# First attention of a two-layer network: the second parts of queries, keys and norms one slot later on VectorE

## The edit

In the loop of VectorE a preparing step of the values stays in its slot. A step of queries, keys or norms is no longer taken in slot n after the maxima of unit n, but in slot n + 1 after the maxima of unit n + 1. (Steps of x, which `prepare` of VectorE leaves alone, do nothing in either place.) The programs of TensorE, ScalarE, GpSimd and the DMA queues are as before, and so are all waits.

```diff
@@ -879,7 +879,10 @@
                     weigh(n)
                     maxima(n)
                 step = ratio_prep_at(n, halves)
-                if step:
+                if step and step[2][0] == "v":
+                    prepare(*step)
+                step = ratio_prep_at(n - 1, halves) if n else None
+                if step and step[2][0] != "v":
                     prepare(*step)
                 if half % 2 == 0 and at in R_XN_AT and half // 2 + 1 < B:
                     normal(half // 2 + 1, R_XN_AT.index(at))
```

## What the kernel has to compute

```python
x = x + _L0_attn_ref(_layernorm(x), w_qkv, b_qkv, w_out, b_out)   # then a low-rank layer,
...                                                               # a second attention, a ternary layer
def _L0_attn_ref(x, w_qkv, b_qkv, w_out, b_out):
    qkv = x @ w_qkv + b_qkv
    q, k, v = jnp.split(qkv, 3, axis=-1)          # each to (row, head, token, 16)
    dot = jnp.einsum('bhid,bhjd->bhij', q, k)
    q_norm_sq = jnp.sum(q * q, axis=-1, keepdims=True)
    k_norm_sq = jnp.sum(k * k, axis=-1, keepdims=True)
    vals = q_norm_sq + k_norm_sq.transpose(0, 1, 3, 2)
    scores = dot * dot / (vals - 2.0 * dot + 1e-06)
    scores = scores + causal_mask
    attn = jax.nn.softmax(scores, axis=-1)
    out = jnp.einsum('bhij,bhjd->bhid', attn, v)
    return out.transpose(0, 2, 1, 3).reshape(Bq, Lq, E) @ w_out + b_out
```

## Where the time went without the edit

| | |
|---|---|
| three runs, median | 2664.49 us |
| profiled execution | 2662.7 us, span 2660.9 us |
| mean granted clock of TensorE | 0.986 of full |
| busy over the span: TensorE, VectorE, ScalarE, GpSimd | 95%, 80%, 75%, 64% |
| `weigh` L798, VectorE, 640 times | 682 ns each |
| `maxima` L808, VectorE, 1024 instructions for 640 units | 490 ns each |
| subtraction of the maxima L923, GpSimd, 1024 times | 728 ns each, idle before 318.3 us |
| dots and denominators L199, TensorE | idle before 33.6 us, of it 17.5 us for the maxima |

### One profiled run, no edit

The page is one execution under the profiler, slowest core; times in us unless marked ns, Lnnn a source line. Parts: engine busy times, 40 slices in busy tenths (PEclk is TensorE's granted clock), DMA queues, the critical chain, the costliest instruction groups (busy, mean ns, idle before and its releaser), DMA issues. The chain is left out here.

```text
span 2660.9 us, 73392 instructions
## 1 busy us (share of the span) xinstructions
PE 2514.8 (95%) x26276; PEld 1807.2 (68%) x26276; DVE 2135.9 (80%) x6793; ACT 2003.7 (75%) x3679; POOL 1693.0 (64%) x3088
## 2 busy tenths in 40 slices
PE   5999999999999999999879999999999999989998
PEld 3677777777777777777523336777777776768887
DVE  5999999999989999998674667888888888746665
ACT  4998999998899998998624447766676667657776
POOL 3767667667667767767451227777776777756555
PEclk8999999999999999999989999999999999999999
DMA  4334234334234434425100126566566556400001
GB/s 124 64 67 83 56 67 84 72 58 84 62 60 84 79 57 78 73 48 86 36 8 1 36 51 115 96 104 106 93 102 104 103 97 98 71 2 25 33 33 40
DMA packets 110378, 182.09 MB, mean 68 GB/s; under 512 B 27008, under 2 KB 96384, under 8 KB 97920
## 3 DMA queue, kind: packets, MB, share of 16 engines
q1 hardware_dynamic: 106176, 175.82, 35.5%
q10 hardware_dynamic: 3840, 1.58, 0.3%
HBM read 116.25 MB, written 60.29 MB: 66 GB/s over the span
## 5 line engine op out<-in xcount | busy, mean ns | idle before, releaser
L923 POOL TENSOR_TENSOR ratio_scores<-ratio_scores,ratio_max_cols 128x512 f32<-128x512 f32 (+3 forms) x1024 | 727.7, 728 | 318.3 <-DVE ratio_max_cols L808 312.5
L199 PE MATMUL bank<-ratio_k_stack,ratio_q_stack 102*128 102x512 bf16 (+7 forms) x2048 | 506.0, 303 | 33.6 <-DVE ratio_max_cols L808 17.5
L1483 DVE CUSTOM_DVE_ANT_0 zeroed_unused<-bank,zeroed_drop 128x512 bf16<-128x512 f32 (+3 forms) x1024 | 439.7, 484 | 107.3 <-PE bank L199 107.2
L808 DVE CUSTOM_DVE_ANT_0 ratio_scores<-bank,ratio_scores 128x512 f32<-128x512 f32 (+3 forms) x1024 | 472.5, 490 | 22.2
L1365 ACT ACTIVATE arena<-bank 128x512 f32<-128x512 f32 x640 | 370.3, 593 | 150.8 <-PE bank L1258 149.4
L657 ACT ACTIVATE ratio_prob<-bank 128x512 f32<-128x512 f32 x640 | 378.7, 592 | 104.9 <-PE bank L555 102.4
L798 DVE TENSOR_TENSOR ratio_scores<-bank,ratio_inverse 128x512 f32<-128x512 f32 x640 | 436.2, 682 | 16.8 <-PE bank L199 9.6
L552 PE MATMUL bank<-const_f_sb,ratio_scores 128*128 128x128 f32 x2560 | 410.0, 274 | 0.9 <-ACT ratio_prob L657 0.9
L646 ACT ACTIVATE ratio_inverse<-bank 128x512 f32<-128x512 f32 x640 | 381.1, 596 | 12.5 <-PE bank L202 12.5
L650 ACT ACTIVATE ratio_inverse<-ratio_inverse 128x1024 f32<-128x1024 f32 x320 | 338.7, 1058 | 10.1
L1617 POOL TENSOR_SCALAR_AFFINE_SELECT arena<-arena 128x256 f32<-128x256 f32 (+1 forms) x640 | 229.1, 364 | 163.7 <-ACT arena L1365 159.8
(11 more groups left out here) (219 smaller groups left out, 4973.6 us busy)
## 6 DMA issues: line engine op xcount, KB each, us to landing
ratio_q_stack<-ratio_parts_q SPq DMA_DIRECT2D x186, 128.0 KB
ratio_k_stack<-ratio_parts_k SPq DMA_DIRECT2D x186, 128.0 KB
zeroed_q_stack<-zeroed_parts_q SPq DMA_DIRECT2D x186, 128.0 KB, 4.4
zeroed_k_stack<-zeroed_parts_k SPq DMA_DIRECT2D x186, 128.0 KB, 7.5
ratio_parts_q<-arena SPq DMA_DIRECT2D x96, 128.0 KB
ratio_parts_k<-arena SPq DMA_DIRECT2D x96, 128.0 KB
zeroed_parts_q<-shared_parts SPq DMA_DIRECT2D x96, 128.0 KB
zeroed_parts_k<-shared_parts SPq DMA_DIRECT2D x96, 128.0 KB
```

Source lines behind the costliest of these rows:

```text
L199: i = e.matmul(bank[:, off:off + w], qs[0:rows, s, hh, ib * P:(ib + 1) * P], ks[0:rows, s, hh, 0:w], start=(k == 0), stop=mask is None, sk ...
L808: i = e.tensor_tensor_reduce(seg, dot_banks[n % 2][:, at], seg, 1.0, 0.0, ALU.mult, ALU.max, mx[:, pair % M_BUFS, c:c + 1])
L923: i = e.tensor_tensor(seg, seg, mx[:, pair % M_BUFS, c:c + 1].to_broadcast([P, w]), ALU.subtract)
L1483: i = e.tensor_tensor_reduce(unused[:, n % 2, at], bank[:, at], drop[:, L - (ib + 1) * P:L], 1.0, 0.0, ALU.add, ALU.max, mx[:, pair % FOLD ...
```

## Measured

New time over old: 0.9962, so close to no change.

The kernel takes 2655.67 us after the change (median of seven runs, 2651.86 to 2659.53), and 2666.9 us before it (seven runs, 2660.02 to 2671.99). The ratio is 0.9962, with a 95% interval of 0.9947 to 0.9976, so about 10 us are gained (6 to 14), less than half of what was forecast. The two profiled executions have spans of 2660.9 and 2650.0 us.

What follows compares the result with a forecast made beforehand. In the first attention VectorE and TensorE were taken to bound each other through the two dot banks. Of 58 us of VectorE idle time (62 steps at 0.93 us), about 40%, 24 us, would be won: 2640 us, range 2618 to 2666.

Steps and rivals of the forecast that it cites:

- VectorE's waits for ScalarE's squares: First attention, before rests of queries or keys: 62 steps at 0.93 us, 58 us idle, fillable with the next unit.
- The sign: Whole kernel: faster by over 0.2% was given a chance of 0.74.
- the dots wait 74.8 us in 900 us for the maxima: First attention: dots wait 74.8 us for maxima, so VectorE's queue is what ends last there most often.
- about 40% of these 58 us, 24 us: First attention, steps of queries and keys: about 40% of 58 us idle time won, 24 us.
- the wait for dots in one step of the queries, 0.3 us: In the step shown VectorE would idle 0.3 us until the dots come, so 1.1 of 1.43 us go.
- half of each gap: VectorE's gaps before rests: half of each turns into the wait for dots or for a projection.
- the projection of keys would come 0.5 us later: TensorE, first attention: key projection waits for the later rest of the queries, coming some 0.5 us later.
- the norms would lose as much: TensorE, first attention: matmuls of the norms likewise come some 0.5 us later.
- TensorE's 45 us of idle time cap the gain: First attention: TensorE, busy 1115 of 1160 us, has only 45 us idle to give back, capping the gain.
- The rival in the prediction: TensorE, 96% busy, is the true limit; 62 delayed matmul groups at 0.5 us, about 2680 us; slower's chance 0.13.
- only as far as GpSimd: GpSimd takes the third part later and subtracts maxima late, but turning lags six units, which absorbs it.

## Afterwards

### Why the prediction was wrong

The main cause of the small gain: VectorE came to the next unit early, but that unit's dots stood in TensorE's queue behind the projection. Each of the rows of 40 slots lost 3.85 us of VectorE's waits for ScalarE and got 3.36 us of waits for TensorE in return, 2.41 of them at the six units that VectorE now weighs early. With the dots moved ahead of the projection on TensorE, and nothing else changed, the kernel took 2643.83 us instead of 2655.67 us (0.9925 and 0.9962 of the time before), and VectorE's wait for dots fell from 52.9 to 17.2 us. The same move took away the key projection's wait for the later rest of the queries (12.0 to 1.1 us), so what was lost is shown for these two waits together and not for each.

- **That VectorE's waits for ScalarE's squares could be filled: right.** The prediction counted 58 us of them in the first attention; 4.3 us were left, all in the start. The sign was right: 0.9962 of the time before, about 10 us faster.
- **That the dots wait 74.8 us in 900 us for the maxima, so that VectorE's queue is what ends last there: read too high.** These are waits of the weight loads, which can pass while earlier matmuls still run. The matmuls themselves waited 8.8 us there, and 5.6 us after the change.
- **That about 40% of these 58 us, 24 us, would be won: wrong, and this is the step that failed.** A row of 40 slots became 0.52 us shorter of 3.85 us taken away, 13%; over 15 rows that is under 8 us. The prediction had subtracted the wait for dots in one step of the queries, 0.3 us, and that step measured 0.36 us. It then took "half of each gap" for all steps, though only the two gaps of the queries are long: 1.47 and 1.44 us in the two halves of a row. Those of the keys were 0.15 and 0.58 us, those of the norms 0.20 us and none, while the new wait in each of the six steps was 0.36 to 0.42 us. An average gap of 0.93 us hid that. Of what was won in these steps, 0.56 us a row then went to a wait for the values' projections and 0.39 us to the wait behind the output projection, told below.
- **That the projection of keys would come 0.5 us later, and that the norms would lose as much: half right.** The distance between the two projections grew from 4.13 to 4.46 us, and it is now a plain sum: projection, dots of the next unit, weighing, maxima, rest. TensorE's idle time before the projections rose from 9.3 to 20.6 us, while before the dots and denominators it fell from 30.7 to 19.1 us. The matmuls of the norms gained only 0.9 us of idle time. The delay does cost: with the rests of the queries back in their own slot and only keys and norms later, it went away (12.0 to 1.0 us), and the rows in which nothing waited for the norms' transfer took 78.12 us, against 78.43 with the queries later too and 78.94 before.
- **That TensorE's 45 us of idle time cap the gain: misleading.** They didn't shrink at all (46 us after), because waits were exchanged on TensorE too. The rival in the prediction, that the time goes up to 2680 us because TensorE at 96% busy is the true limit, is refuted by the time itself. TensorE's load did hide a part of the gain, though. With the mask's 1024 matmuls left out, the reordering again brought 10 us (2645.92 to 2636.24 us), but its rows became 1.36 us shorter instead of 0.51 wherever nothing waited for the norms' transfer, and that wait rose from 1.7 to 13.7 us.
- **Not seen: the transfer behind the norms.** The prediction followed the later parts only as far as GpSimd. The parts of the norms are then sent by DMA and have to lie in the stacks when the next half begins. TensorE waited for this 0.9 us before the change and 2.9 us after it. With keys and norms alone later it waited 10.0 us, and the kernel took 2665.72 us, 0.9998 of the time before, although the rows without this wait are 0.8 us shorter than before.
- **Not seen either: what lies behind the three steps.** Later in every second half TensorE does the output projection of a row, 1.94 us, and the dots are queued behind it. A VectorE that comes there sooner waits longer:

```profile
620.61 0.69 DVE L798 TENSOR_TENSOR ratio_scores<-bank,ratio_inverse 128x512 f32<-128x512 f32 x1 [0.20 <-PE bank L199]
```

```profile
617.70 0.69 DVE L798 TENSOR_TENSOR ratio_scores<-bank,ratio_inverse 128x512 f32<-128x512 f32 x1 [0.59 <-PE bank L199]
```

The first line is of before, the second of after. The 0.45 us won between the queries and the values of that half were gone at this place, so that the whole gain comes from the other halves, 0.50 us each.

What stays open: how the 10 us divide among queries, keys and norms, as the queries alone were never moved, and the run with keys and norms alone carries the wait for the norms' transfer. The first attention accounts for 7 of the 10.9 us between the two profiled spans. The rest lies in untouched stages; whether chance made it isn't shown.

### What to carry to other kernels

An idle time is worth what the work put into it finds ready. Before moving work into a gap, look at where its own inputs stand in the queue of the engine that makes them: here the next unit's matmuls stood behind the very projection whose result the gap had waited for, and moving them ahead of it doubled the gain. The two moves belong together: moving the dots ahead on TensorE alone cost 97 us (up to 27 of them by a halved clock, an estimate) and with the reordering on VectorE it brought 20 us against before, so a move that failed by itself is worth another try once the other engine can use it. Price gaps one by one, not by their mean, and follow a whole period, since time won early in it can be handed back at a later queue. Where a run's total says that nothing was gained, compare single periods: here a wait for one DMA transfer, present in some rows and absent in others, hid a gain of 0.8 us a row.

### What the runs showed of the hardware

The rounding on VectorE (bf16 from f32, both in SBUF) takes longer when it starts while a GpSimd instruction is running. In a step of the norms it took 0.57 us beside a subtraction of maxima on GpSimd, and 0.43 us in a step of the keys in which GpSimd was waiting (timeline of the kernel before, GpSimd and VectorE):

```profile
603.91 0.83 POOL L923 TENSOR_TENSOR ratio_scores<-ratio_scores,ratio_max_cols 128x384 f32<-128x384 f32 x1
...
604.45 0.57 DVE L778 CAST ratio_n_parts<-ratio_norm_rest 64x512 bf16<-64x512 f32 x1
```

```profile
600.60 0.43 DVE L769 CAST arena<-arena 128x512 bf16<-128x512 f32 x1
```

The GpSimd instruction ends at 604.74 us and the rounding at 605.02 us, 0.28 us later. This interval is the same everywhere. In the first attention of six of the traces (before the change, after it, both orders without the mask, both orders changed, and keys and norms alone later) 136 roundings start with over 0.15 us of a GpSimd instruction left (up to 0.39 us). Every one of them ends 0.27 to 0.28 us after that instruction, so it takes 0.44 to 0.68 us. With GpSimd idle the same rounding takes 0.42 to 0.43 us.

In the Trainium skill, the page SBUF — State Buffer, section "SBUF: two separate sides", says that VectorE and GpSimd share one pair of SBUF ports under an exclusive lock, which VectorE needs for instructions in a two-port mode or with two inputs from SBUF, and that the one that comes second is blocked until the other's instruction ends. The traces agree for these roundings: each takes 0.27 to 0.28 us on top of what is left of the GpSimd instruction when it starts.

After the change GpSimd reaches its part of a split before VectorE does and stands waiting: its wait for the rounded norms rose from 3.9 to 15.3 us between 200 and 1100 us. So the rounding of the norms fell from 595 to 443 ns on average (groups of 20 to 1190 us, before and then after):

```profile
L778 DVE CAST ratio_n_parts<-ratio_norm_rest 64x512 bf16<-64x512 f32 x30 | 17.9, 595 | 1.0
```

```profile
L778 DVE CAST ratio_n_parts<-ratio_norm_rest 64x512 bf16<-64x512 f32 x30 | 13.3, 443 | 1.0
```

The whole rounding fell by 0.51 us a row, as much as the row became shorter. That this is the gain isn't shown: the short gaps behind VectorE's maxima grew by 0.43 us a row at the same time. What the row would have won without the shorter rounding wasn't tried.

TensorE's granted clock was at full (2.4 GHz) through the first attention from 50 us on in the kernel before, in the one after the change and in the one with both orders changed. With the dots moved ahead on TensorE but the old order on VectorE it was at half (1.2 GHz) in 15 stretches of 3.4 us (one of 6.8), mostly one a row. In one step of the keys it fell while TensorE stood still for 2.14 us, and the projection behind took 3.23 us instead of 1.98.
